# Residual block of two 3x3 convolutions: second weights prepared inside the first convolution, one of three low-part subtractions moved to VectorE, residual loads reordered

**Profiler page.** The page is one execution under the profiler, slowest core; times in us unless marked ns, Lnnn a source line. Parts: engine busy times, 40 slices in busy tenths (PEclk is TensorE's granted clock), DMA queues, the critical chain, the costliest instruction groups (busy, mean ns, idle before and its releaser), DMA issues.

```text
span 1472.3 us, 19175 instructions
## 1 busy us (share of the span) xinstructions
PE 1132.3 (77%) x5802; PEld 1030.9 (70%) x5802; DVE 1145.5 (78%) x1562; ACT 854.4 (58%) x1263; POOL 462.5 (31%) x211
## 2 busy tenths in 40 slices
PE   5999999999999998899999999999999400000000
PEld 5999999999999997899999999999999400000000
DVE  8999999999999996988888888888888642223324
ACT  3655555655565556677777777777777532322224
POOL 3444444444444552433334333333333100000000
PEclk9999999999999999899999999999999755555555
DMA  4454454444452210022245455444230799999999
GB/s 163 157 191 188 189 193 174 174 174 174 174 191 106 96 44 0 0 89 87 93 186 196 184 194 191 179 174 174 87 131 16 277 429 430 431 429 429 430 429 409
DMA packets 28098, 296.83 MB, mean 202 GB/s; under 512 B 3888, under 2 KB 3888, under 8 KB 4912
## 3 DMA queue, kind: packets, MB, share of 16 engines
q1 hardware_dynamic: 22608, 245.25, 42.2%
q10 hardware_dynamic: 5472, 51.38, 8.2%
HBM read 174.59 MB, written 122.03 MB: 201 GB/s over the span
## 4 chain that ended last, share of the span: by engine, by line
issue 52%; POOL 26%; DMA 18%; DVE 1%; ACT 1%; POOLq 1%; ACTq 0%; DVEq 0%
POOL v_lo L417 26%; DMA slots<-conv_spill 11%; DMA out<-slots 4%; DMA xbuf<-in_x 3%; DVE slots L860 1%; ACT slots L611 1%; POOLq L422 1%; POOLq L416 0%; POOLq L77 0%; ACTq L615 0%; POOLq L417 0%; DVE affine L781 0%; DVE tiny L779 0%; DVE affine L782 0%; POOL ident L403 0%
## 5 line engine op out<-in xcount | busy, mean ns | idle before, releaser
L417 POOL TENSOR_TENSOR v_lo<-v_rows,v_hi 128x1008 fp32r<-128x1008 f32 x192 | 460.2, 2429 | 666.8 <-ACT v_hi L469 666.8
L913 PE MATMUL conv_psum<-d_hi,w2T 128*128 128x398 f32 (+2 forms) x864 | 286.6, 336 | 10.3 <-issue 10.3
L913 PE MATMUL conv_psum<-d_hi,w1T 128*128 128x398 f32 (+2 forms) x864 | 286.0, 335 | 2.6 <-ACT slots L488 1.5
L913 PE MATMUL conv_psum<-d_lo,w2T 128*128 128x398 f32 (+2 forms) x864 | 284.9, 334 | 0.0
L913 PE MATMUL conv_psum<-d_lo,w1T 128*128 128x398 f32 (+2 forms) x864 | 284.4, 333 | 0.0
L507 ACT ACTIVATE squares<-slots,minus_shift 128x1008 bf16 (+3 forms) x192 | 225.0, 1172 | 15.0 <-ACT squares L507 12.4
L893 PE MATMUL conv_psum<-v_lo,w1T 128*128 128x512 f32 x576 | 227.2, 394 | 0.0
L893 PE MATMUL conv_psum<-v_lo,w2T 128*128 128x512 f32 x576 | 227.2, 394 | 0.0
L893 PE MATMUL conv_psum<-v_hi,w2T 128*128 128x512 f32 x576 | 226.7, 394 | 0.0
L893 PE MATMUL conv_psum<-v_hi,w1T 128*128 128x512 f32 x576 | 226.6, 393 | 0.0
L860 DVE SCALAR_TENSOR_TENSOR slots<-slots,affine,xbuf 128x3136 f32<-128x3136 f32 (+1 forms) x30 | 97.4, 3265 | 160.9 <-DMA slots<-conv_spill 155.2
(11 more groups left out here) (78 smaller groups left out, 1457.5 us busy)
## 6 DMA issues: line engine op xcount, KB each, us to landing
conv_spill<-slots SPq DMA_DIRECT2D x44, 1568.0 KB, 6.1
slots<-conv_spill SPq DMA_DIRECT2D x44, 1568.0 KB, 10.8
slots<-in_x SPq DMA_DIRECT2D x31, 1568.0 KB, 8.9
out<-slots ACTq DMA_DIRECT2D x30, 1568.0 KB, 11.7
xbuf<-in_x SPq DMA_DIRECT2D x28, 1568.0 KB, 52.9
xbuf_w<-in_x SPq DMA_DIRECT2D x4, 1568.0 KB, 49.9
out<-slots ACTq DMA_DIRECT2D x4, 784.0 KB, 10.3
slots<-in_L_conv_w SPq DMA_DIRECT2D x2, 576.0 KB, 9.7
```

The lines of the kernel that those rows point to most:

```text
L417: nc.gpsimd.tensor_tensor(pair_window(1, k), pair_rows(k), pair_window(0, k).bitcast(F32), ALU.subtract).then_inc(pool_lo_ready, 1)
L913: last = nc.tensor.matmul(bank_run(CHUNK_BANK[j], r1 - r0), w[:, kh * 3 + kw, :], run(d_plane[half], r0 - WINO + 1, r1 - WINO + 1, kw - 1) ...
```

**Old kernel.**

| what | us |
|---|---|
| time, median of 3 runs (1474.11 to 1474.4) | 1474.4 |
| time of the profiled execution | 1474.11 |
| its span | 1472.3 |
| PE busy (share of the span) | 1132.3 (77%) |
| DVE busy | 1145.5 (78%) |
| ACT busy | 854.4 (58%) |
| POOL busy | 462.5 (31%) |
| one image in phase 1 (d_lo at 504.10 and at 521.66) | 17.56 |
| DVE idle in it, all ahead of d_lo | 1.21 |
| end of the w2 copies on ACT, after the last image of phase 1 | 587.94 |
| first ReLU of phase 2 starts, released by the affine | 588.63 |

**Computes.**

```python
def conv3x3(x, wq):                      # pad 1, stride 1, NCHW; 9 shifted 1x1 convolutions
    xp = jnp.pad(x, ((0, 0), (0, 0), (1, 1), (1, 1)))
    for kh in range(3):
        for kw in range(3):
            out = out + jnp.einsum('bchw,oc->bohw', xp[:, :, kh:kh + H, kw:kw + W], wq[:, :, kh, kw])
    return out
# lsq_quantize: round(clip(w / alpha_s, -4, 3)) * alpha_s;  batchnorm: mean and variance over (0, 2, 3)
out = jax.nn.relu(batchnorm(conv3x3(x, lsq_quantize(w1, alpha1)), gamma1, beta1))
out = batchnorm(conv3x3(out, lsq_quantize(w2, alpha2)), gamma2, beta2)
return jax.nn.relu(out + x)
```

**Modification.** Four things are rearranged. The transposes of w2 go, in three lots, behind the third chunk of images 10, 11 and 12, all into PSUM bank 7, and ScalarE copies each lot behind the casts of the same step; TensorE waits for the copies before it starts images 11, 12 and 13. The low part of the first pair of v planes is made by VectorE (between the totals and the second sum) and not by GpSimd, which keeps the other two. In the last step of each phase the totals are added before the second sum and not after the rows. The residual buffer in the space of w2 is taken last (index 6), the one over the direct planes gets index 5, and its load is issued ahead of those of 3 and 4, behind the wait for the last sums.

```diff
--- before.py
+++ after.py
@@ -107,7 +107,7 @@
                    for k, part in enumerate(("hi", "lo"))]
         m1, m3, d1, s1 = (placed(name, N, F32, TEMPS + k * N) for k, name in enumerate(("m1", "m3", "d1", "s1")))
         xbuf = [placed(f"xbuf{b}", PIX, F32, b * PIX)[:, :] for b in range(ARENA_XBUFS)]
-        xbuf.insert(5, nc.alloc_sbuf_tensor_at("xbuf_w2", [C, PIX], F32, offset=w2_base)[:, :])
+        xbuf.append(nc.alloc_sbuf_tensor_at("xbuf_w2", [C, PIX], F32, offset=w2_base)[:, :])
         ident = sb("ident", [C, C], BF16)
         alpha_in = sb("alpha_in", [C, 2], F32)
         gb = sb("gamma_beta", [C, 4], F32)
@@ -175,8 +175,8 @@
 
 
         HI = PAIRS + 1
-        LO = 1
-        PLO = 3
+        LO = 2
+        PLO = 2
         SR = 6
         RR = 4
 
@@ -233,8 +233,9 @@
 
 
         W_LOTS = [[(0, 8), (8, 9), (9, 17), (17, SUMS)], [(0, 8), (8, 16), (16, SUMS)]]
-        W_BANK = [[0, 1, 2, 3], [6, 7, 0]]
-        EXPLICIT = 10
+        W_BANK = [[0, 1, 2, 3], [7, 7, 7]]
+        W2_FIRST = 10
+        EXPLICIT = 14
         TAKES = 6
 
         def w_bank(k, h):
@@ -373,16 +374,20 @@
             sp.wait_ge(lo_ready, STEPS * LO)
             sp.wait_ge(pool_lo_ready, STEPS * PLO)
             load_residual(2)
-            for b in range(2):
-                sp.wait_ge(y2_stored[b], 16 * (SPILL // 2))
 
             sp.wait_ge(chunk_done, STEPS * NC)
+            sp.wait_ge(sums_ready, STEPS * SR)
+            load_residual(5)
+
             sp.wait_ge(m_done, STEPS * M)
             load_residual(3)
             load_residual(4)
-            load_residual(5)
-
-            sp.wait_ge(sums_ready, STEPS * SR)
+            for b in range(2):
+                sp.wait_ge(y2_stored[b], 16 * (SPILL // 2))
+
+
+            sp.wait_ge(m_done, STEPS * M)
+            sp.wait_ge(chunk_done, STEPS * NC)
             load_residual(6)
 
             for j in range(IMAGES):
@@ -412,7 +417,7 @@
                 nc.gpsimd.memset(plane[:, D_PLANE - 1:D_PLANE].bitcast(F32), 0.0).then_inc(pads_ready, 1)
 
             def lo_of_pairs(g):
-                for k in range(PAIRS):
+                for k in (1, 2):
                     pool.wait_ge(hi_ready, g * HI + (k + 2))
                     nc.gpsimd.tensor_tensor(pair_window(1, k), pair_rows(k), pair_window(0, k).bitcast(F32),
                                             ALU.subtract).then_inc(pool_lo_ready, 1)
@@ -513,7 +518,8 @@
                 nc.scalar.activation(y, y, ACT.Relu, bias=affine[:, 0, 1:2],
                                      scale=affine[:, 0, 0:1]).then_inc(relu_ready, 1)
 
-            def step(g, p, b, phase, first=False, second=False, last=False, input_ready=None, relu_next=None):
+            def step(g, p, b, phase, first=False, second=False, last=False, input_ready=None, relu_next=None,
+                     w2_lot=None):
                 if not last:
                     input_ready()
                     hi_direct(g + 1, p + 1)
@@ -529,6 +535,8 @@
                     square(g - 1, p + (SLOTS - 1), 1 - b, phase, 2)
                 if not last:
                     hi_pairs(g + 1)
+                if w2_lot is not None:
+                    take_w2(w2_lot)
                 if relu_next is not None:
                     relu_next()
                 if not last:
@@ -555,14 +563,14 @@
                 take_chunk(0, 0, 0, j)
             phase1(0, 0, 0, first=True)
             phase1(1, 1, 0, second=True)
-            with act.Fori(1, (IMAGES - 2) // 2) as i:
+            for n in range(2, EXPLICIT):
+                phase1(n, n % 2, n // 2, w2_lot=n - W2_FIRST if n in range(W2_FIRST, W2_FIRST + 3) else None)
+            with act.Fori(EXPLICIT // 2, (IMAGES - 2) // 2) as i:
                 for b in range(2):
                     phase1(i * 2 + b, b, i)
             phase1(IMAGES - 2, 0, (IMAGES - 2) // 2)
             step(IMAGES - 1, IMAGES - 1, 1, 0, last=True)
             finish_phase(IMAGES - 1, IMAGES - 1, 1, 0)
-            for h in range(3):
-                take_w2(h)
 
 
             def phase2(m, b, first=False, second=False, last=False, landed=None):
@@ -661,8 +669,6 @@
             def make_v(g):
                 v = [rows_of(v_rows[:, k * N:(k + 1) * N]) for k in range(M)]
                 dve.wait_ge(qp_ready, g * 2 + 1)
-                if not (isinstance(g, int) and g == 0):
-                    dve.wait_ge(pool_lo_ready, g * PLO - 2)
                 nc.vector.tensor_tensor(v[0], q_of(2), q_of(1), ALU.add)
                 nc.vector.tensor_tensor(v[1], q_of(2), q_of(1), ALU.subtract).then_inc(v_ready, 1)
                 dve.wait_ge(qp_ready, g * 2 + 2)
@@ -674,6 +680,11 @@
                 both = v_rows[:, 4 * N:6 * N].rearrange("c (two r w) -> c r two w", two=2, w=W)
                 q4 = q_rows[:, :].rearrange("c (i four w) -> c i four w", four=4, w=W)
                 nc.vector.tensor_tensor(both, q4[:, :, 2:4, :], q4[:, :, 0:2, :], ALU.subtract).then_inc(v_ready, 1)
+
+            def lo_of_pair(g, k):
+                dve.wait_ge(hi_ready, g * HI + (k + 2))
+                nc.vector.tensor_tensor(pair_window(1, k), pair_rows(k), pair_window(0, k).bitcast(F32),
+                                        ALU.subtract).then_inc(lo_ready, 1)
 
             def lo_direct(g, p):
                 dve.wait_ge(hi_ready, g * HI + 1)
@@ -744,12 +755,12 @@
                     make_v(g + 1)
                 first_difference(g)
                 second_difference(g)
-                if not first and input_ready is not None:
+                if not first:
                     add_totals(g - 1, 1 - b, phase)
+                if input_ready is not None:
+                    lo_of_pair(g + 1, 0)
                 second_sum(g)
                 rows_out(g, p, b)
-                if input_ready is None:
-                    add_totals(g - 1, 1 - b, phase)
                 if first:
                     find_shift(g, phase)
 
@@ -791,6 +802,7 @@
             def first_planes(g, p):
                 make_qp(g, p)
                 make_v(g)
+                lo_of_pair(g, 0)
 
             dve.wait_ge(w_landed[0], 16)
             link(clip_taps(0))
@@ -875,13 +887,13 @@
                 first_step = isinstance(g, int) and g == 0
                 for k in range(M):
                     if k == 0:
-                        pe.wait_ge(pool_lo_ready, g * PLO + 1)
+                        pe.wait_ge(lo_ready, g * LO + 2)
                         if not first_step:
                             pe.wait_ge(m_copied, g * 2 - 1)
                     if k == 2:
+                        pe.wait_ge(pool_lo_ready, g * PLO + 1)
+                    if k == 4:
                         pe.wait_ge(pool_lo_ready, g * PLO + 2)
-                    if k == 4:
-                        pe.wait_ge(pool_lo_ready, g * PLO + 3)
                     if not first_step:
 
                         if k in (1, 2, 3):
@@ -931,14 +943,13 @@
                 if j == NC - 1:
                     pe.wait_ge(wT_ready, TAKES)
 
-            def second_weights():
-
-                pe.wait_ge(w_int_ready[1], 2)
-                pe.wait_ge(evac_done, IMAGES * NC)
-                pe.wait_ge(m_copied, IMAGES * 2 - 1)
-                for h in range(3):
-                    transpose_lot(1, h)
-                pe.wait_ge(wT_ready, 2 * TAKES)
+            def lot_of_w2(n):
+                def transposes(j):
+                    if j == NC - 1:
+                        pe.wait_ge(w_int_ready[1], 2)
+                        pe.wait_ge(evac_done, n * NC + 2)
+                        transpose_lot(1, n - W2_FIRST)
+                return transposes
 
             pe.wait_ge(ident_ready, 1)
             pe.wait_ge(w_int_ready[0], 1)
@@ -947,11 +958,14 @@
             pe.wait_ge(wT_ready, 2)
             pe.wait_ge(pads_ready, PADS)
             convolve(0, wT[0], rest_of_w1)
-            convolve(1, wT[0])
-            with pe.Fori(1, IMAGES // 2) as i:
+            for n in range(1, EXPLICIT):
+                if n in range(W2_FIRST + 1, W2_FIRST + 4):
+
+                    pe.wait_ge(wT_ready, TAKES + (2, 5, TAKES)[n - 1 - W2_FIRST])
+                convolve(n, wT[0], lot_of_w2(n) if n in range(W2_FIRST, W2_FIRST + 3) else None)
+            with pe.Fori(EXPLICIT // 2, IMAGES // 2) as i:
                 for b in range(2):
                     convolve(i * 2 + b, wT[0])
-            second_weights()
             convolve(IMAGES, wT[1])
             convolve(IMAGES + 1, wT[1])
             with pe.Fori(IMAGES // 2 + 1, IMAGES) as i:
```

**After the run.** New time over old: 1.0103, so slower.

| | us |
|---|---|
| before, median (1474.11 to 1474.56) | 1474.4 |
| after, median (1488.96 to 1489.82) | 1489.61 |
| ratio, 95% interval | 1.0103 (1.0085 to 1.0120) |
| profiled execution after; its span | 1491.95; 1490.0 |

The change costs 15.2 us.

The account below looks back on a forecast made before the run. The prediction took TensorE to bound the two convolutions, at 17.57 us per image. Its terms, 9.3 + 1.5 + 1.0 + 2.0 = +13.8 us, led from 1474.4 to about 1488; it named 1487.5 us, between 1481.5 and 1492.

Parts of the forecast that it names:

- TensorE waits for ScalarE's copies of w2: Before the next image, in three images: 3 x 1.95 us, 3.01 us of copies, about 0.15 us of signal each; 9.3 us.
- nothing was given back at the boundary: Between the phases: w2's transposes and copies were already hidden, copies ending at 587.94, the ReLU waiting until 588.63.
- The transposes: On TensorE in the three images: 24 transposes of w2 come on top of the wait, 1.5 us.
- VectorE's new work: In the image loop: a 1.2 us subtraction per image meets 1.2 us of idle time; the period holds.
- The early totals: Last image of each convolution: totals before the second sum, which waits for squares; +1.0 us on the chain to the affine.
- the late loads: Before the tail: residual loads start after the last sum, at 1158.84 not 1157.83, and that sum comes 1.0 us later; +2.0 us.
- its neighbours would get shorter: On VectorE: GpSimd's third less work should shorten the ops that it slows; no size given.

**Why the prediction was right, and the term that it missed.**

The prediction added up +13.8 us, which gives 1488.2, and then named 1487.5 us without a reason for the difference. The kernel took 1489.61 us, +15.2 us. The mechanism was the one that it described; one term was missing, and the range of 1481.5 to 1492 us was wide enough to cover it.

**The main cause, as predicted: TensorE waits for ScalarE's copies of w2.** Before, TensorE worked without a gap in the loop at 17.57 us per image, and the preparation of w2 lay at the boundary of the phases, where ScalarE waited for the batch norm in any case (copies done at 587.94, first ReLU at 588.63). The change put the copies behind ScalarE's casts of the next image's planes, which in the kernel before ended 1.95 us after TensorE had begun that image, and TensorE now waited for the copies before it began. With only this wait moved behind the next image's first chunk the kernel took 1479.45 us, 10.2 us less. With the whole preparation back at the boundary it took 1477.46 us, with the rest of the change in place: 12.2 of the 15.2 us come from moving the preparation of w2 into the images. That nothing was given back at the boundary was right too: it took 35.59 us with the preparation in it and 35.60 without.

**The size of the wait.** It was put at 9.3 us (three times 1.95 us to the end of the casts, 3.01 us of copies, 0.15 us of signal each). With the clock held up by filler matmuls the three images took 10.3 us more than ordinary ones; less the 1.4 us of transposes that leaves 8.9 us. In the changed kernel's trace the copies took 3.2 us in all (1.39, 1.13 and 0.69) and TensorE started 0.05 us behind them, so the 0.15 us of signal was too much; the casts ended about 1.8 us after TensorE could have begun. The transposes had been put at 1.5 us, for 24 of them. That was a misreading: w2 has 21 (9 taps and 12 for the Winograd form), which the trace before shows complete in 1.35 us, and the three images paid 1.4 us for them.

**What the sum missed: the clock behind the wait.** The prediction let TensorE go on at full speed after each wait. After being idle for 3.02 and 2.32 us it restarted at a granted clock of 0.50 (1.2 instead of 2.4 GHz), after 2.76 us it fell to 0.50 about 1.1 us into its work, and each time matmuls were 0.33 us apart instead of 0.18 for some 3 us. In the profiled execution that cost 4.3 us over the three images; filling the waits with matmuls whose result is thrown away kept the clock at 1.00, and the median fell by 1.4 us, from 1489.61 to 1488.25. The trace before had shown the same after the 10.34 us gap at the boundary, 0.50 and then 1.00 some 6 us into the work:

```profile
592.72 0.67 PE L913 MATMUL conv_psum<-d_hi,w2T 128*128 128x398 f32 x1 [10.34 <-issue]
...
595.00:597.00 2.00, 2.00 (x8) 1.99 (x7) 2.00 (x3) 1.30 (x1) 0.00 (x0) 0.50 0.00 0
...
599.00:601.00 2.00, 2.00 (x13) 2.00 (x12) 1.90 (x2) 2.00 (x4) 2.00 (x1) 1.00 0.00 0
```

The Trainium skill, "TensorE: Matmul & The Clock Gate", section "What's actually happening", says that the throttled state is the default and activity lifts it, and that the same kernel shows different counts of slow matmuls from run to run. By that rule a wait can cost more than its length, and by an amount that differs between executions. The filled waits agree with the first. With the second agrees that the profiled execution took 2.3 us more than the median at a mean granted clock of 0.887 against 0.888 to 0.889; which of the stretches at half clock the timed executions had is not known.

**The loop took VectorE's new work for nothing, as predicted.** VectorE was idle for 1.2 us per image and got a subtraction of 1.22 us; and its `p_rows` and `q_rows` got faster (1850 to 1202 and 2921 to 2255 ns) since GpSimd ran less beside them, so its busy time stayed (1145.5 and 1141.8 us), and its idle time ahead of `d_lo` was 1.9 to 2.0 us in the middle of phase 1, where it had been 1.2. With this part alone the kernel took 1474.67 us, ratio 1.0000. The Trainium skill, "GPSIMD Engine Reference", section "1. Specifications", states that GpSimd shares its SBUF interfaces with VectorE and that the two contend when a VectorE instruction has two inputs in SBUF; `p_rows` is one, and it took 3.17 us beside GpSimd and 1.20 without.

**The early totals and the late loads, as predicted.** They were put at 1.0 us at the boundary and 1.0 us more for the order of the loads on top of the same 1.0 us at the end, 3.0 us in all. The boundary grew by 0.95 us, the last four residual loads ahead of the tail started 2.04 us later beyond what the images had lost, and with just these parts and the low part the kernel took 1477.46 us, +2.9 us. How the 2.04 us split between the totals and the order of the loads was read from the trace and not run apart: VectorE's second sum came about 0.95 us later, and the rest, 1.09 us, is the wait for the last sum.

The sum of what was measured is 8.9 us of waits, 1.4 of transposes, 1.4 of clock and 2.9 of the other parts, 14.6 us. The remaining 0.6 us of the 15.2 is open. About as much remains in the times with the later wait (1479.45 us) and with the filled waits (1488.25 us). The start of an execution varies by about that much: from the cast of image 0 to that of image 1 four of the six profiled executions took 19.0 us and two 19.8. That this makes up the rest is not shown.

**What to carry to other kernels.**

Work that is hidden in the wait between two phases can be free, as it was here (35.59 us with it and 35.60 without); moved into a loop that one engine bounds, it must also not make that engine wait. Look at what the other engine does just before it would serve the new request, and place the wait at the first real conflict (here the next write to the bank, one 3.3 us chunk later) and not at the head of the next round. When you price a gap in TensorE's work, add a slow stretch behind it as well as its length; here it was 4.3 us for three gaps in the profiled execution and 1.4 us by the medians.

**What the runs showed of the hardware beyond what was expected.**

A gap of 2.32 us in TensorE's work was enough for a granted clock of 0.50 behind it in the profiled execution, and behind a gap of 2.76 us the clock fell only when TensorE had been at work again for 1.1 us. The prediction had counted gaps by their length alone. Work added in the gaps made the kernel faster: 42 matmuls more, 1.4 us less by the medians. And a third of GpSimd's work taken over by VectorE left VectorE's busy time where it was. That its neighbours would get shorter was expected; that they would pay back all of the 78.0 us of new subtractions was not.
